# A relational graph layer on one core: a drain of GpSimd between its last gather and its part of the batch norm

## The chip, the cores and the metric

One Trainium2 chip, one core. The metric is device time in microseconds (us) of one execution of the program. The engines are TensorE (PE; its weight loads PEld), VectorE (DVE), ScalarE (ACT), GpSimd (POOL) and SyncE (SP), which here only issues DMAs.

## The reference

50,000 edges, sorted by their target node `dst`, carry a message from `src` through the weight matrix of their relation (8 relations, 256 x 256 each). The messages are summed per node (3,125 nodes), normalized over the nodes per feature (batch norm with `gamma` and `beta`), added to `x`, and normalized over the features per node.

```python
all_h = jnp.einsum('ni,rio->nro', h, weight)
msg = all_h[src, rel]
agg = jax.ops.segment_sum(msg, dst, num_segments=h.shape[0])
mean = jnp.mean(agg, axis=0)
var = jnp.mean(jnp.square(agg - mean), axis=0)
out = (agg - mean) * jax.lax.rsqrt(var + BN_EPS) * gamma + beta
# and then
x = _layernorm(x + out, axis=-1)
```

## The kernel before

The edges go in 391 chunks of 128. For each chunk GpSimd gathers the 128 rows of `x` that the edges name (an indirect DMA into one of 16 slots of `rows`, line 284), VectorE builds a 0/1 matrix `select` from the edges' targets and relations (line 533), TensorE sums rows into a window of nodes and relations with two products (`sum_chunk`, line 748, into `sums`), and VectorE adds the window into the ring `ring` (line 539). Between the sums TensorE multiplies finished parts of the ring, 128 nodes at a time, with the weights (`project`, line 717, into `proj`), and ScalarE copies the result into `agg_t`, feature-major: two halves of 128 features on the partitions, nodes along the row (line 353). VectorE takes the statistics of each piece of 128 nodes there (line 508).

Everything is written out by hand: each engine has its own program and engines meet at semaphores. GpSimd's program has four parts in this order. First the constants and 16 gathers. Then a branch on a flag (line 301): its usual side runs a loop of 23 rounds with 16 gathers each and then the last 23 gathers; its other side, for inputs whose edges do not fit the windows, isn't executed here. Then, behind the end of the branch, GpSimd's share of the batch norm (lines 322 to 327): for each half it waits for `bn_ready` and applies scale and shift to its pieces, given in `POOL_PIECES` as ranges of node tiles. The first half has the tiles 4 to 9, 10 to 14, 15 to 19 and 20 to 24, the second 15 to 19 and 20 to 24. Last its share of the layer norm (lines 329 to 332): the tiles 12, 16, 17, 19 and 21, each after `ln_shift_ready`.

ScalarE does the other pieces of the batch norm (line 369), among them the tiles 0 to 3 of the first half. `bn_ready` comes from VectorE: it counts up behind `bn_shift` (line 522), which follows the statistics of the last node tile, and these follow TensorE's last projection. Then TensorE goes through the 25 tiles in order, turns each half of a tile of `agg_t` back to node-major (line 828, or line 826 together with an addition of `x` for the tiles in `PE_ADDS`, which are 1, 3, 6, 8, 13, 14, 18, 20 and 23), and waits for the affine piece that holds the tile. VectorE adds `x` (line 646) and takes statistics (line 651), ScalarE, GpSimd and VectorE normalize the tiles into `z`, and SP stores `z` in six sets (`SETS`, line 264) and two last pieces (lines 268 and 269), in order, each after the tiles in it are done.

Of the kernel before, what the change touches and what calls it, by code (L numbers as in the profile page):

```python
# [75 lines left out]
def build(nc, x, src, dst, rel, weight, gamma, beta, out):  # L76
    with ExitStack() as ctx:
# [146 lines left out]
        def set_of(t):  # L224
            return next(g for g, (first, end) in enumerate(SETS) if t < end)
# [47 lines left out]
        @block.gpsimd  # L273
        def _(pool):
            pool.memset(ident[:, :], 0.0).then_inc(consts, 1)
            pool.wait_ge(consts, 1)
            pool.affine_select(out=ident[:, :], in_=ident[:, :], compare_op=ALU.not_equal, fill=1.0,
                               base=0, pattern=[[-1, P]], channel_multiplier=1).then_inc(consts, 1)
            pool.iota(lattice[:, :, :], pattern=[[REL_STRIDE, RELS], [1, WINDOW]], base=0, channel_multiplier=0,
                      allow_small_or_imprecise_dtypes=True).then_inc(consts, 1)  # L280
            pool.iota(chunk_no[:, 0, :], pattern=[[P, BLOCKS]], base=0, channel_multiplier=1).then_inc(consts, 1)

            def gather(slot, indices, done, edges=P):
                pool.indirect_dma_start(  # L284
                    out=rows[0:edges, slot, :], out_offset=None, in_=x[:, :],
                    in_offset=bass.IndirectOffsetOnAxis(ap=indices, axis=0)).then_inc(done, 16)

            def gather_part(h, n, last=P):
                for k in range(n):
                    edges = last if k == n - 1 else P  # L290
                    gather(h * PART + k, staged[0:edges, h, k:k + 1], gathered[h * PART + k], edges)


            pool.wait_ge(first_staged, 16)
            gather_part(0, PART)
            for h in range(1, PARTS):
                pool.wait_ge(stage_loaded[h], 1)
                gather_part(h, PART)
            pool.wait_ge(flag_ready, 1)
            bad = pool.value_load(violations[0:1, 0:1], min_val=0, max_val=1)  # L300
            with pool.If(bad < 1):
                with pool.Fori(1, PHASES) as i:  # L302
                    for h in range(PARTS):

                        pool.wait_ge(stage_loaded[h], i + 1)
                        pool.sem_inc(part_started, 1)
                        gather_part(h, PART)
                for n in range(-(-REST // PART)):
                    pool.wait_ge(stage_loaded[n % PARTS], PHASES + 1 + n // PARTS)
                    left = REST - n * PART  # L310
                    gather_part(n % PARTS, min(PART, left), LAST_EDGES if left <= PART else P)
            with pool.Else():
                pool.iota(lattice_tile[:, :, :], pattern=[[REL_STRIDE, RELS], [1, P]], base=0, channel_multiplier=0,
                          allow_small_or_imprecise_dtypes=True).then_inc(g_lattice, 1)
                for g in range(GROUPS):
                    with pool.Fori(g * GROUP * CHUNKS, (g + 1) * GROUP * CHUNKS) as n:
                        pool.wait_ge(g_staged, n + 1)
                        pool.sem_inc(part_started, 1)
                        gather(0, staged[:, 0, 0:1], g_gathered[g])


            for h in range(HALVES):
                pool.wait_ge(bn_ready, h + 1)
                for first, end in POOL_PIECES[h]:
                    part = agg_t[:, h, NODE_0 + first * P:NODE_0 + end * P]
                    pool.tensor_scalar(part, part, bn_scale[:, h:h + 1], bn_shift[:, h:h + 1],  # L326
                                       ALU.mult, ALU.add).then_inc(pool_affined[h], 1)

            for t in POOL_NORMS:
                pool.wait_ge(ln_shift_ready, 1 + set_of(t))  # L330
                pool.tensor_scalar(z[:, t, :], z[:, t, :], ln_rs[:, t:t + 1], ln_shift[:, t:t + 1],  # L331
                                   ALU.mult, ALU.add).then_inc(pool_normed, 1)
# [113 lines left out]
        def _(dve):  # L446
# [78 lines left out]
            with dve.If(bad < 1):  # L525
# [34 lines left out]
                with dve.Fori(0, PHASES) as i:  # L560
                    _, places = nc.values_load_multi_w_load_instructions(  # L561
                        place[0:1, bass.ds(i * PHASE, PHASE)], engines=(mybir.EngineType.DVE,),
                        min_val=0, max_val=RING - 1, skip_runtime_bounds_check_because="masked with RING - 1")

                    away = (i + RING_TILES - 1) & (RING_TILES - 1)
                    fold_margin(i, i * PHASE, (away + RING_TILES - 1) // RING_TILES)
                    for k in range(PHASE):
                        c = i * PHASE + k
                        if k == PHASE // 2:
                            dve.wait_ge(tile_cleared, i + 2)  # L570
                        if k == 4:
                            for o in range(HALVES):
                                dve.wait_ge(agg_copied[o], i + 1)
                                measure(o, i, i * P, P)

                        dve.wait_ge(multiplied, c + LOOKAHEAD - SEL_SLOTS + 1 + PHASE)
                        build_select(c + LOOKAHEAD, k + LOOKAHEAD)
                        add_window(c, k, places[k])
                _, places = nc.values_load_multi_w_load_instructions(
                    place[0:1, PHASES * PHASE:CHUNKS], engines=(mybir.EngineType.DVE,),  # L580
                    min_val=0, max_val=RING - 1, skip_runtime_bounds_check_because="masked with RING - 1")
# [270 lines left out]
```

## Time and profile before

| | us |
|---|---|
| median of 3 runs | 540.25 |
| lowest and highest | 538.78 and 540.55 |
| the profiled execution's own time | 539.27 |
| its span in the trace | 537.4 |
| GpSimd busy | 380.0 (71% of the span) |
| TensorE busy | 449.6 (84%) |
| VectorE busy | 313.4 (58%) |
| ScalarE busy | 100.3 (19%) |
| the 391 gathers, busy | 371.0 |
| last gather begins | 492.91 |
| GpSimd's first affine piece begins | 504.78 |

A share of busy time is a mean over stages with different limits. The chain that ended last tells which work the end waited for. "Idle before" is the time in which the engine did nothing ahead of an instruction, with what ended it. Register, branch, semaphore and similar instructions are not counted as busy and have no rows of their own.

### The profile page before, as it was taken

How to read it: one execution, taken by the hardware profiler on the slowest of the kernel's cores; microseconds unless marked ns; L12 is line 12 of the kernel's file. 1: busy time of each engine (PE TensorE's matmuls, PEld its weight loads, DVE VectorE, ACT ScalarE, POOL GpSimd, SP SyncE). 2: the span in 40 equal slices, each digit the busy share in tenths (PEclk: the TensorE clock that was granted, in tenths of full speed). 3: DMA queues.
4: the chain of work that ended last, by engine and by line, in shares of the span. 5: the costliest groups of instructions: out<-in, count | busy, mean ns of one | idle time of the engine just before them, and what ended most of it. 6: DMA issues, size and time to landing. Idle time of an engine off the chain costs nothing.

```text
span 537.4 us, 12107 instructions
## 1 busy us (share of the span) xinstructions
PE 449.6 (84%) x3338; PEld 411.4 (77%) x3338; DVE 313.4 (58%) x1009; ACT 100.3 (19%) x210; POOL 380.0 (71%) x410
## 2 busy tenths in 40 slices
PE   2888988988988988988988988888988988989681
PEld 1888977887987877877887877777777887889670
DVE  7566665555556565565565565566465565455494
ACT  6022022022022022022012112112111111100352
POOL 6777777777777777777777777777777777775301
PEclk9999999988989999999988999999998988999986
DMA  8494333333333333333333333333333333333025
GB/s 246 120 294 152 107 103 103 106 107 101 104 107 105 103 104 107 104 103 106 107 104 102 106 107 102 103 107 107 103 102 107 106 102 104 107 106 88 5 71 169
DMA packets 29544, 60.48 MB, mean 113 GB/s; under 512 B 7552, under 2 KB 17036, under 8 KB 29532
## 3 DMA queue, kind: packets, MB, share of 16 engines
q0 software_dynamic: 18768, 51.23, 32.8%
q1 hardware_dynamic: 10350, 8.90, 5.3%
q10 hardware_dynamic: 414, 0.20, 0.1%
q8 instruction: 7, 0.11, 0.1%
q14 instruction: 5, 0.04, 0.0%
HBM read 57.10 MB, written 3.20 MB: 112 GB/s over the span
## 4 chain that ended last, share of the span: by engine, by line
POOL 40%; issue 24%; PE 22%; DVE 7%; DVEq 3%; ACT 1%; DMA 1%; POOLq 0%; ACTq 0%
POOL rows L284 40%; PE sums L748 11%; PE proj L717 10%; DVEq L561 2%; DVE ring L539 1%; DVE ln_stats L651 1%; ACT z L441 1%; DVE ring L550 1%; DMA rows<-in_x,staged 1%; DVE z L646 1%; DVE ring L552 1%; DVE select L533 1%; DVEq L550 0%; PE proj L736 0%; POOLq L302 0%
## 5 line engine op out<-in xcount | busy, mean ns | idle before, releaser
L284 POOL DMA_INDIRECT rows<-in_x,staged x391 | 371.0, 949 | 121.0 <-issue 115.7
L748 PE MATMUL sums<-select,rows 128*128 128x128 f32 x1564 | 267.6, 296 | 63.0 <-DVE select L533 32.0
L748 PEld LDWEIGHTS sums<-select,rows 128*128 128x128 f32 x1564 | 213.5, 198 | 97.5 <-issue 49.8
L539 DVE TENSOR_TENSOR ring<-ring,sums 128x256 f32 x391 | 165.0, 422 | 155.5 <-PE sums L748 151.5
L717 PE MATMUL proj<-ring,w_sb 128*128 (+1 forms) x1664 | 250.4, 282 | 0.7 <-DVE ring L552 0.7
L717 PEld LDWEIGHTS proj<-ring,w_sb 128*128 128x128 f32 x1664 | 221.9, 198 | 0.9 <-DVE ring L552 0.9
L533 DVE TENSOR_SCALAR select<-lattice,key 128x128 f32<-128x128 f32 x391 | 122.4, 313 | 9.2 <-DVE ring L552 5.8
L350 ACT ACTIVATE staged<-source 128x4 int32 (+1 forms) x97 | 19.7, 205 | 344.5 <-PE sums L748 344.4
L397 ACT ACTIVATE ring<-zeros 128x2048 f32 x23 | 43.9, 1910 | 0.0
L550 DVE TENSOR_TENSOR ring<-ring (+1 forms) x24 | 10.2, 426 | 39.4 <-issue 39.4
L353 ACT ACTIVATE agg_t<-proj 128x128 f32 (+1 forms) x52 | 14.4, 277 | 68.5 <-PE proj L717 68.5
L508 DVE BATCH_NORM_STATS2 stats<-agg_t (+2 forms) x56 | 13.4, 279 | 5.1 <-ACT agg_t L353 5.0
L331 POOL TENSOR_SCALAR z<-z,ln_rs,ln_shift 128x256 f32<-128x256 f32 x5 | 2.7, 555 | 15.9 <-DVE ln_shift L669 15.9
L326 POOL TENSOR_SCALAR agg_t<-agg_t,bn_scale,bn_shift 128x640 f32<-128x640 f32 (+1 forms) x6 | 5.3, 892 | 11.5 <-DVE bn_shift L522 11.5
L828 PE MATMUL sums<-ident,agg_t 128*128 128x128 f32 x32 | 6.1, 305 | 3.7 <-DVEq L640 2.9
L552 DVE TENSOR_SCALAR ring<-zeros 128x256 f32 (+1 forms) x24 | 7.3, 303 | 0.8
L828 PEld LDWEIGHTS sums<-ident,agg_t 128*128 128x128 f32 x32 | 4.4, 156 | 4.3 <-issue 3.1
L651 DVE BATCH_NORM_STATS2 ln_stats<-z 128x6 f32<-128x256 f32 x16 | 6.5, 409 | 1.4 <-PE proj L826 1.4
L646 DVE TENSOR_TENSOR z<-z,sums 128x256 f32<-128x256 f32 x16 | 6.5, 407 | 1.0 <-PE sums L828 1.0
L441 ACT ACTIVATE z<-z,ln_shift,ln_rs 128x256 f32<-128x256 f32 x10 | 5.8, 594 | 2.4 <-DVE ln_shift L669 2.4
L700 PE MATMUL turned<-ident,src_f 128*128 128x128 f32 (+1 forms) x4 | 1.1, 390 | 5.7 <-ACT src_f L344 5.7
L700 PEld LDWEIGHTS turned<-ident,src_f 128*128 128x128 f32 (+1 forms) x4 | 0.7, 203 | 6.0 <-issue 6.0
(78 smaller groups left out, 70.5 us busy)
## 6 DMA issues: line engine op xcount, KB each, us to landing
rows<-in_x,staged POOLq DMA_INDIRECT x391, 2.8
z<-in_x SPq DMA_DIRECT2D x1, 3072.0 KB
w_sb<-in_L_gnn_weight SPq DMA_DIRECT2D x1, 2048.0 KB
out<-z SPq DMA_DIRECT2D x3, 640.0 KB
out<-z SPq DMA_DIRECT2D x1, 512.0 KB
out<-z SPq DMA_DIRECT2D x1, 384.0 KB
out<-z SPq DMA_DIRECT2D x1, 256.0 KB
src_rows<-in_src ACTq DMA_DIRECT2D x1, 192.0 KB
```

The source lines that it names most:

```text
L284: pool.indirect_dma_start(out=rows[0:edges, slot, :], out_offset=None, in_=x[:, :], in_offset=bass.IndirectOffsetOnAxis(ap=indices, axis=0 ...
L350: act.activation(staged[:, h, :], source[:, bass.ds(column, PART)], ACT.Copy).then_inc(stage_loaded[h], 1)
L353: act.activation(agg_t[:, o, bass.ds(column, count)], proj[:, o, 0:count], ACT.Copy).then_inc(done, 1)
L397: act.activation(ring[:, :, :, bass.ds(((i + RING_TILES - 1) & (RING_TILES - 1)) * P, P)], zeros[:, None, None, :].to_broadcast([P, HALVES ...
L508: return dve.bn_stats(stats[:, o, bass.ds(slot, 1), :], agg_t[:, o, bass.ds(column, count)])
L533: dve.tensor_scalar(select[:, k % SEL_SLOTS, :, :], lattice[:, :, :], key[:, bass.ds(c, 1)], None, ALU.is_equal).then_inc(selected, 1)
L539: dve.tensor_tensor(ring[:, :, :, bass.ds(at, WINDOW)], ring[:, :, :, bass.ds(at, WINDOW)], sums[:, k % SUM_SLOTS, 0:DIM].rearrange("p (h ...
L550: dve.tensor_tensor(to, to, of, ALU.add).then_inc(margin_added, 1)
L552: dve.tensor_scalar(of, zeros[:, None, None, 0:WINDOW].to_broadcast([P, HALVES, RELS, WINDOW]), 0.0, None, ALU.add).then_inc(margin_folded, 1)
L646: dve.tensor_tensor(z[:, t, :], z[:, t, :], row_slot(t), ALU.add).then_inc(z_ready, 1)
L717: last = pe.matmul(proj[:, o, 0:P], w_sb[:, r, h, o * P:(o + 1) * P], ring[:, h, r, bass.ds(at, P)], start=(m == 0), stop=(m == STEPS // 2 ...
L748: last = pe.matmul(sums[:, k % SUM_SLOTS, h * P:(h + 1) * P], rows[:, k, h * P:(h + 1) * P], select[:, k % SEL_SLOTS, :, :].rearrange("p r ...
```

## The change

One line is added to GpSimd's program, behind the end of the branch and ahead of the loop over the halves. `drain` is an instruction in GpSimd's own program; it names no tile and no semaphore, and by its name it is over once the work given to the engine before it is done. Both sides of the branch reach it, once per execution. Nothing else differs; later lines have numbers one higher.

```diff
@@ -319,6 +319,7 @@
                         gather(0, staged[:, 0, 0:1], g_gathered[g])
 
 
+            pool.drain()
             for h in range(HALVES):
                 pool.wait_ge(bn_ready, h + 1)
                 for first, end in POOL_PIECES[h]:
```

## Rows read from the trace of the kernel before

**Rows 1.** The page: span, busy times, and the chain that ended last.
```profile
span 537.4 us, 12107 instructions
...
PE 449.6 (84%) x3338; PEld 411.4 (77%) x3338; DVE 313.4 (58%) x1009; ACT 100.3 (19%) x210; POOL 380.0 (71%) x410
...
POOL 40%; issue 24%; PE 22%; DVE 7%; DVEq 3%; ACT 1%; DMA 1%; POOLq 0%; ACTq 0%
```

**Rows 2.** Groups by line, GpSimd: busy us, mean ns, idle before and its releasers.
```profile
L284 POOL DMA_INDIRECT rows<-in_x,staged x391 | 371.0, 949 | 121.0 <-issue 115.7 <-ACT staged L350 3.0 <-DMA staged<-in_src 2.3
...
L326 POOL TENSOR_SCALAR agg_t<-agg_t,bn_scale,bn_shift 128x768 f32<-128x768 f32 x1 | 1.0, 984 | 11.0 <-DVE bn_shift L522 11.0
```

**Rows 3.** The waits of the whole span: us in total, times, longest us.
```profile
POOL rows L284 <- issue: 115.7, 380, 0.3
```

**Rows 4.** Timeline of GpSimd from 490: start us, us, what, idle before.
```profile
492.91 0.91 POOL L284 DMA_INDIRECT rows<-in_x,staged  x1 [0.30 <-issue]
504.78 3.55 POOL L326 TENSOR_SCALAR agg_t<-agg_t,bn_scale,bn_shift 128x768 f32<-128x768 f32 x4 [10.97 <-DVE bn_shift L522]
508.82 1.73 POOL L326 TENSOR_SCALAR agg_t<-agg_t,bn_scale,bn_shift 128x640 f32<-128x640 f32 x2 [0.49 <-DVE bn_shift L522]
523.11 0.55 POOL L331 TENSOR_SCALAR z<-z,ln_rs,ln_shift 128x256 f32<-128x256 f32 x1 [12.55 <-DVE ln_shift L669]
...
528.10 1.09 POOL L331 TENSOR_SCALAR z<-z,ln_rs,ln_shift 128x256 f32<-128x256 f32 x2 [1.09 <-DVE ln_shift L669]
```

**Rows 5.** The chain that ended last, in order of time: start us, us, what.
```profile
487.91 3.71 DMA rows<-in_x,staged
491.66 0.71 PE sums L748 x4
...
498.24 7.43 PE proj L717 x64
...
508.76 0.50 ACT agg_t L369
509.26 0.04 issue
509.31 0.33 PE sums L828
```

**Rows 6.** Timeline of GpSimd at the start, around the opening barrier.
```profile
0.33 0.12 POOL L842 MEMSET const-uint8-127<- 128x1 uint8 x1
0.74 0.20 POOL L275 MEMSET ident<- 128x128 f32 x1 [0.29 <-POOLq L842]
```

**Rows 7.** DMA: code queues, gather landing, and GB/s from 493 to 505 in 40 slices.
```profile
q8 instruction: 7, 0.11, 0.1%
q14 instruction: 5, 0.04, 0.0%
...
rows<-in_x,staged POOLq DMA_INDIRECT x391, 2.8
...
GB/s 0 218 205 14 0 208 65 0 0 0 0 0 0 0 0 0 0 0 0 0 0 0 0 0 0 0 0 0 0 0 0 0 0 0 55 0 0 0 55 0
```

**Rows 8.** Timeline of TensorE: the last sums, and the transposes of tiles 4 and 5.
```profile
496.23 0.61 PE L748 MATMUL sums<-select,rows 128*128 128x128 f32 x4
...
512.53 1.06 PE L828 MATMUL sums<-ident,agg_t 128*128 128x128 f32 x4
```

**Rows 9.** Line 326: what its engine waited for, and who waited for it.
```profile
  DVE bn_shift L522: 11.5, 2
who waited for it (us, times):
busy tenths in 40 slices 0000000000000000000000000000000000000300
```

**Rows 10.** Timeline of SP from 529: the last two sets.
```profile
529.26 0.37 SPq L264 DMA_DIRECT2D out<-z  x1
530.09 0.37 SPq L264 DMA_DIRECT2D out<-z  x1
```

## The prediction

> **What bounds the kernel now.** I read the page first: its span, its busy shares and the chain that ended last [rows 1]. GpSimd holds 40% of that chain with the gathers of line 284, and the 24% called issue is mostly the short gap ahead of each of them. The groups by line [rows 2] say the same as a sum: 391 gathers of 949 ns are 371.0 us, with 121.0 us idle ahead of them, 115.7 of it 0.30 us at a time. That is 391 x 1.25 = 489 us of a span of 537.4. So until the last gather the kernel runs at GpSimd's pace. After it stands a tail of 537.4 - 493.8 = 43.6 us, and the change stands at the start of that tail.
>
> The timeline of GpSimd [rows 4] shows the place. The last gather begins at 492.91 and is recorded for 0.91 us, to 493.82. The next recorded work of GpSimd is its first piece of the batch norm at 504.78, with 10.97 us idle before it, released by VectorE's `bn_shift` of line 522. The reader is to see that this gap is no cost of GpSimd: it waits there for the statistics. The chain [rows 5] shows what those wait for. It leaves GpSimd at 487.91 with a DMA piece, goes to TensorE, spends 7.43 us from 498.24 in the last 64 projection matmuls, and reaches line 369 on ScalarE and then TensorE's transposes at 509.31. From there on no piece of the chain is GpSimd's.
>
> **The change part by part.** It removes nothing and moves nothing. It adds one drain on GpSimd, executed once, behind the last gather (and behind the end of the branch at line 301) and ahead of the wait for `bn_ready`. No other engine gets an instruction or a wait. On GpSimd, the work queued behind the drain is six pieces of the affine (line 326) and five normalizations (line 331); it issues no DMA after this place. SP waits for the five normalizations when it stores; TensorE waits for the six pieces.
>
> Term 1, the drain's own execution with nothing outstanding. The trace has no record of a drain, but at its start GpSimd passes the opening barrier between the last constant memset and `ident` [rows 6]: 0.33 + 0.12 = 0.45 to 0.74, that is 0.29 us for everything there. I take that as the price of an idle drain at most.
>
> Term 2, what it waits for. The lower bound is nothing: the last gather's record is over at 493.82. The middle bound is GpSimd's own pace: a gather occupies it 1.25 us from start to start, so what is left of the last one behind its record is at most 0.34 us (492.91 + 1.25 = 494.16), if gathers don't overlap. The upper bound is the landing of the data. The median from issue to landing is 2.8 us, and the chain has one DMA piece of 3.71 us [rows 5, 7]. From the start of the last gather that is 492.91 + 3.71 = 496.62. The DMA row of the stretch from 493 to 505 has the last software traffic in its fifth and sixth slice of 0.3 us, so up to about 495.1, and TensorE begins its last pair of sums at 496.23, which it can't do before the data is there [rows 7, 8]. So the drain ends between 493.8 and 496.9 (496.62 + 0.29). I take 494.5, nearest to GpSimd's own pace, since the chain gives no row in which GpSimd waits for data it asked for.
>
> [...]
>
> The cover. The drain would have to last past 504.78 - 0.29, so over 10.7 us, before anything of GpSimd's starts later. The value that I take uses 0.7 us of that and the upper bound 3.1 us. And behind it stands a second cover: the first piece (984 ns, tiles 4 to 9 of the first half) is done at 505.76, and TensorE first reads it in the group of four transposes at 512.53 (tiles 4 and 5; tiles 0 to 3 come from ScalarE's piece) [rows 8]. That is 6.8 us more. The six pieces as a whole have no one waiting for them in the trace: the list of who waited is empty [rows 9]. So a drain costs the path nothing until it lasts 10.97 + 6.8 = 17.7 us, and the kernel's sum is 0.
>
> The sum: the profiled execution took 539.27 us, its span 537.4 and 1.9 around it. Plus 0 gives 539.3. The median of the three runs before is 540.25, 1.0 above the profiled one, and a median after should scatter like it (538.78 to 540.55). I forecast 540.1, near the median.
>
> **The rivals.** First, the long drain: GpSimd's drain waits for something far slower than the last gather, for example for a clean-up of the whole queue of 391 gathers. It decides from 17.7 us on, and each us beyond delays TensorE's tile 4 and the tail by one. For a loss of 0.3% (1.6 us) it would need 19.3 us. Taken as 20 ns of clean-up for each of 391 gathers it would be 7.8 us and hidden; at 60 ns each it would be 23.5 us, +5.8, so 545.9. Against it: the trace has no gap on GpSimd with gathers behind it that is not accounted for by a semaphore, and 380 of the gathers have the gap of 0.3 us that nothing explains further [rows 3]. Nothing supports such a price.
>
> Second, slower through the code. GpSimd's tail is longer by one instruction, and its fetches of code (q8 and q14 together have 12 packets over the span [rows 7]) may fall at another place. Before the affine this is covered as above. It decides ahead of the last two normalizations: they end at 528.10 + 1.09 = 529.19, SP issues the store that needs them at 529.26 and the next one at 530.09 [rows 4, 10]. With 0.37 us for the first issue, the slack there is 530.09 - 529.63 = 0.46 us. A fetch priced like one landing, 2.8 us, would then cost 2.3 us: 540.1 + 2.3 = 542.4. For it: the tail has no other cover of GpSimd that thin. Against it: one instruction in a tail of some twenty shifts a boundary with a chance of a few per cent only.
>
> Third, faster or slower through the pace of the gathers: 391 intervals of 1.25 us weigh so much that 4 ns on each make 1.6 us. If the placement of the program changed that interval, the time would be 538.5 or 541.7. Against it: the loop's code stands before the drain, so I see no reason that favours either sign.
>
> Fourth, the change does not do what it says: the drain returns at once because the gathers count as done when handed over. The time is the forecast's, and only the length of the drain would tell it apart.
>
> **How the numbers follow.** The forecast of no effect, with the fourth rival in it: 0.90. The long drain 0.02, the code 0.04, the pace 0.02 for each sign. About 0.3% is what a measurement of this kernel can tell from no change; the three runs alone are 0.33% apart, so a share of 0.03 of the forecast falls out of that bound on each side. Faster by over 0.3%: 0.02 + 0.03 = 0.05. Slower: 0.02 + 0.04 + 0.02 + 0.03 = 0.11, of which I give 0.02 back, since the pace rival reaches 0.3% only at its end: 0.09. The same: 0.86. The range that holds 8 in 10 is the scatter of the runs before widened a little on each side: 538.4 to 541.9. The bounds of the unknown cost add nothing to it, since both are hidden.
>
> **What would show it.** In the profile after, the last gather should again start near 493 and the first affine near 505, released by `bn_shift`, with about 11 us idle before it or the drain recorded within that gap; if recorded, it should end before 497. The chain should not contain GpSimd after the last gather. A first affine piece that is released by "issue" or by the queue, or starts over 0.3 us after `bn_shift`, refutes the first cover; a wait of TensorE's line 828 or 826 for line 326 refutes the second; another interval than 1.25 us of the gathers points to the third rival, and a gap ahead of line 331 that no `ln_shift` ends points to the second.

## The result, and the profile after

| | before | after |
|---|---|---|
| median of 4 runs, us | 539.88 | 535.84 |
| lowest and highest | 538.78 and 540.55 | 535.53 and 536.59 |
| the profiled execution | 539.27 | 536.59 |
| its span | 537.4 | 534.8 |

The ratio is 0.9927, with a 95% interval of 0.9914 to 0.994: 4.0 us faster. I had forecast 540.1 us, with 538.4 to 541.9 as the range, and gave "faster by over 0.3%" a chance of 0.05. The forecast was wrong: its sum was no change, and the kernel became faster.

The page of the kernel after shows no part of this gain among its busy times:

```profile
span 534.8 us, 12108 instructions
...
POOL 40%; issue 24%; PE 23%; DVE 7%; DVEq 3%; ACT 1%; DMA 1%; POOLq 1%; ACTq 0%
...
L284 POOL DMA_INDIRECT rows<-in_x,staged x391 | 371.1, 949 | 121.0 <-issue 115.4
```

The gathers are as long as they were [rows 2], and the chain [rows 1] has one share more, 1% of GpSimd's queue. The timeline of GpSimd after answers to [rows 4]:

```profile
492.93 0.91 POOL L284 DMA_INDIRECT rows<-in_x,staged  x1 [0.30 <-issue]
505.53 3.56 POOL L327 TENSOR_SCALAR agg_t<-agg_t,bn_scale,bn_shift 128x768 f32<-128x768 f32 x4 [11.69 <-DVE bn_shift L523]
...
529.26 1.09 POOL L332 TENSOR_SCALAR z<-z,ln_rs,ln_shift 128x256 f32<-128x256 f32 x2 [1.09 <-DVE ln_shift L670]
```

The last gather starts 0.02 us later than before, and all that follows is late too: the first affine piece by 0.75 us, the last two normalizations by 1.16. The first 0.75 come from a gather whose data was slower to land, 4.28 us where [rows 5] has 3.71:

```profile
489.19 4.28 DMA rows<-in_x,staged
```

That gather stands ahead of the last one, and of the added drain. A kernel without an added drain (the one with three more gathers, below) has its first affine piece at 505.61, as late as here, so such a lateness comes without the drain too. Yet the span is 2.6 us shorter. The gain lies behind the last normalization, where my prediction had looked for nothing. The instructions of line 77, which are the closing barrier of the program and stand in the engines' queues (a "q" behind the engine), show it. Columns: engine and operation, count, duration in ns (min, median, max), first and last start in us. Before:

```profile
L77 PEldq DRAIN  x1: 1273/1273/1273, 524.8 to 524.8; - x1
L77 POOLq DRAIN  x1: 9167/9167/9167, 528.0 to 528.0; - x1
L77 ACTq DRAIN  x1: 631/631/631, 529.5 to 529.5; - x1
L77 DVEq DRAIN  x1: 901/901/901, 529.5 to 529.5; - x1
...
L77 SPq DRAIN  x1: 7/7/7, 533.4 to 533.4; - x1
L77 SPq EVENT_SEMAPHORE  x1: 17/17/17, 537.4 to 537.4; - x1
```

After:

```profile
L77 POOLq DRAIN  x1: 1221/1221/1221, 529.2 to 529.2; - x1
...
L77 SPq DRAIN  x1: 7/7/7, 534.5 to 534.5; - x1
...
L77 SPq EVENT_SEMAPHORE  x1: 17/17/17, 534.7 to 534.7; - x1
```

Each kernel ends with a drain of every engine and a semaphore at which they meet. Before, GpSimd's drain lasts 9.17 us from 528.0 and so ends at 537.2, 8.0 us behind GpSimd's last instruction (529.19). SP has seen its stores land by 533.4 and then waits. After, GpSimd's closing drain ends at 530.4, 0.1 us behind its last instruction, and SP's stores are what comes last. The waits of SP from 530 on give the difference (us in total, times, longest us), before:

```profile
SPq L77 <- PEq L77: 4.0, 1, 4.0
SPq L77 <- DMA out<-z: 1.7, 1, 1.7
```

and after:

```profile
SPq L77 <- DMA out<-z: 1.7, 1, 1.7
...
SPq L77 <- PEq L77: 0.2, 1, 0.2
```

The wait of 4.0 us has shrunk to 0.2, so 3.8 us are gone from the end; with the tail 1.1 us later (the drain of SP at 534.5, not 533.4) the span of these two executions fell by 2.6. The medians fell by 4.0, and the interval of the ratio, which is 3.2 to 4.6 us, holds the 3.8. The row names TensorE's queue, but TensorE's drain was over at 524.8 + 1.3 = 526.1. GpSimd's ended at 537.2, and SP's semaphore comes 0.2 us behind that, at 537.4: the wait was for GpSimd, and the name isn't the one that came last.

And the 8.0 us have moved to the place of the added drain. The one instruction of line 322 after:

```profile
L322 POOLq DRAIN  x1: 22434/22434/22434, 479.4 to 479.4; - x1
```

The record starts while 12 gathers are not yet done, so its length is not the drain's own. Its end is 479.4 + 22.4 = 501.8, 8.0 us behind the end of the last gather (493.84), and 3.7 us before the first affine piece. So the drain is dear and hidden there, and the closing one, which had been dear and exposed, is cheap.

### The profile page after: what moved, and what is told of

Same layout as the page of the kernel before. It is cut to its first block, busy times and chain, and to the rows that moved or that the text cites. A ratio compares the mean times of both kernels' runs of the same rounds, so it can differ in the third digit from the quotient of the medians.

```text
span 534.8 us, 12108 instructions
## 1 busy us (share of the span) xinstructions
PE 450.0 (84%) x3338; PEld 412.6 (77%) x3338; DVE 311.3 (58%) x1009; ACT 100.3 (19%) x210; POOL 380.1 (71%) x410
## 4 chain that ended last, share of the span: by engine, by line
POOL 40%; issue 24%; PE 23%; DVE 7%; DVEq 3%; ACT 1%; DMA 1%; POOLq 1%; ACTq 0%
POOL rows L284 40%; PE sums L749 11%; PE proj L718 10%; DVEq L562 2%; DVE ring L540 1%; DVE ln_stats L652 1%; ACT z L442 1%; DMA rows<-in_x,staged 1%; DVE ring L551 1%; DVE ring L553 1%; DVE z L647 1%; DVE select L534 0%; DVEq L551 0%; POOLq L322 0%; PE proj L827 0%
## 5 line engine op out<-in xcount | busy, mean ns | idle before, releaser
L534 DVE TENSOR_SCALAR select<-lattice,key 128x128 f32<-128x128 f32 x391 | 120.3, 308 | 9.2 <-DVE ring L553 5.9
```

Source lines behind the costliest of these rows:

```text
L534: dve.tensor_scalar(select[:, k % SEL_SLOTS, :, :], lattice[:, :, :], key[:, bass.ds(c, 1)], None, ALU.is_equal).then_inc(selected, 1)
```

## The experiments

My theory after the result: the first drain behind the gathers costs GpSimd 8.0 us, and the change pays this at a place with 11 us of cover instead of at the end. The rivals: the place or the following work matters; it is the wait for data; or the price is another at another place. A second question was what the price depends on.

**A later drain.**

```diff
-            pool.drain()
             for h in range(HALVES):
 ...
+            pool.drain()
             for t in POOL_NORMS:
```

> The same drain, but behind GpSimd's six affine pieces and ahead of its first normalization. In the kernel before, GpSimd idles there from 510.55 to 523.11 (12.55 us). My theory now: the first drain behind the gathers costs about 8.0 us wherever it stands (before: the closing drain ends 8.0 us after the last normalization; after: the added drain ends 8.0 us after the last gather), and the gain of 4 us is that cost taken off the end of the program. Then this one is over at about 518.6, is hidden as well, and the time is that of the changed kernel, 535.8 (535 to 537), with a closing drain that ends within 0.1 us of the last normalization. Rival: the gain comes from what follows the gathers closely (the affine pieces, the code's place); then a drain 17 us later would give less, up to nothing (539.9).

Measured: 536.65 us, ratio 0.9935 (0.9915 to 0.9954). The added drain and the closing one:

```profile
L329 POOLq DRAIN  x1: 9813/9813/9813, 509.7 to 509.7; - x1
```
```profile
L77 POOLq DRAIN  x1: 1225/1225/1225, 529.9 to 529.9; - x1
```

It ends at 519.5, again 8.0 us behind GpSimd's last work (509.73 + 1.74 = 511.47), though the record of the last gather was over 17 us before that (494.6). The gain is the same within the intervals. Neither the place nor the affine matters, only that the drain is covered.

**Waiting for the data without a drain.**

```diff
+                for k in range(PHASE):
+                    pool.wait_ge(gathered[k], 16 * (PHASES + (REST - k + PHASE - 1) // PHASE))
```

> No drain; instead GpSimd waits on the 16 semaphores of the gathers behind its last gather, until every row has landed. Theory of a drain that does work of its own for past gathers: a wait on their data replaces nothing of it, the closing drain again ends 8.0 us after the last normalization, and the time is that of before, 539.9 (539 to 541). Rival: what counts is that GpSimd is idle or has seen its data land before it goes on; then the time falls to 535.8 and the closing drain is short.

Measured: 539.65 us, ratio 0.9993 (0.9983 to 1.0003).

```profile
L77 POOLq DRAIN  x1: 9167/9167/9167, 527.0 to 527.0; - x1
```

The closing drain is the same to the nanosecond. A wait for the rows replaces nothing of it: the 8.0 us are spent by a drain, and not by a wait for data.

**Between two normalizations, where nothing covers it.**

```diff
             for t in POOL_NORMS:
+                if t == 19:
+                    pool.drain()
```

> The drain between GpSimd's normalizations of tiles 17 and 19. There it has no cover: it begins behind tile 17 at about 527.0 and by its 8.0 us is over at 535.0, tiles 19 and 21 follow to 536.1, and the store of their set is issued at 536.2 and not at 529.3, with the two behind it in SP's order. The last store lands 6.9 us later than before less what the DMA queue gives back (0 to 0.5), and in exchange the end of the program no longer waits 4.0 us for the closing drain: 539.9 + 6.9 - 4.0 - 0.3 = 542.5, range 541.5 to 543.5. Rival: what the end waited for before was not the drain's 8 us, and a drain here simply adds (547 or more) or is hidden (under 540).

Measured: 544.47 us, ratio 1.0084 (1.0065 to 1.0104). Timeline of GpSimd:

```profile
527.67 1.10 POOL L333 TENSOR_SCALAR z<-z,ln_rs,ln_shift 128x256 f32<-128x256 f32 x2 [2.25 <-DVE ln_shift L671]
536.91 1.10 POOL L333 TENSOR_SCALAR z<-z,ln_rs,ln_shift 128x256 f32<-128x256 f32 x2 [8.14 <-issue]
```

The gap of 8.14 us is as expected and the time isn't: 2.0 us above my 542.5 and outside of my range. 1.8 of them stand in the first row: tile 17 is over at 528.77 here, and at 527.00 in the profile before, from which I had taken it. The tail's place differs from one execution to the next, and the granted clock of TensorE goes with it. The stretch from 506 to 518 (columns: window, length, busy us of PE, PEld, DVE, ACT and POOL, granted clock, DMA share, GB/s), before and here:

```profile
506.00:518.00 12.00, 8.36 (x45) 7.32 (x46) 8.98 (x31) 5.37 (x11) 4.07 (x5) 0.86 0.02 4
```
```profile
506.00:518.00 12.00, 8.65 (x41) 7.37 (x39) 7.25 (x26) 4.13 (x9) 4.81 (x6) 0.72 0.01 3
```

Read 1 us at a time, the clock in this stretch is 1.00 or 0.50, with 0.65 twice before and 0.59 once here where it changes: about 3.4 us at 0.50 before (between 510 and 514), about 6.8 here (between 509 and 516), and none (1.00 throughout) in the kernel that waits for the data, where tile 17 is over at 525.92. TensorE had idled 2.93, 2.95 and 2.93 us ahead of its first transpose in the three. That transpose is also 0.73 us later here than before. A single profile was a poor base for a number of this size. That both directions occur, 0.7% faster with cover and 0.8% slower without, settles that the price is GpSimd's time and that the place decides what it costs.

**Ahead of the last 23 gathers, and in every round.** The first has one drain behind 368 gathers, the second 22 drains, the first behind 32 and the others behind 16.

```diff
+                pool.drain()
                 for n in range(-(-REST // PART)):
```

> The drain stands behind 368 of the 391 gathers, ahead of the last 23, where GpSimd's pace sets the end, and nothing hides it. Theory A, a cost for each gather since the last drain (8.0 us / 391 = 20.4 ns each): the drain holds GpSimd 7.5 us, the closing drain has 23 gathers left, 0.5 us, and is hidden under the last stores; the time is 535.8 + 7.5 less what the last buffers' slack gives back (about 1), so 542 to 544. Theory B, a fixed cost of the first drain behind any gather: 8.0 us here and 8.0 us again in the closing drain, so 539.9 + 8 less that slack, 546 to 549.

```diff
                 with pool.Fori(1, PHASES) as i:
                     for h in range(PARTS):
 ...
                         gather_part(h, PART)
+                    pool.drain()
```

> A drain at the end of each of the 22 rounds of the gather loop, 16 gathers each. Theory A (20.4 ns for each gather): each holds GpSimd 0.33 us plus what a drain breaks off of the pipeline, 0.1 to 0.4 us, so 22 x 0.4 to 0.7 = 10 to 16 us more than the changed kernel, 545 to 552, and a short closing drain (39 gathers, 0.8 us). Theory B (fixed 8.0 us): 22 x 8 = 176 us more, above 700.

Measured: 542.07 us, ratio 1.0042 (1.0029 to 1.0055), and 609.06 us (one execution, like every time from here on that has no ratio). The gap behind 368 gathers, and the closing drain with 23 left:

```profile
472.68 0.95 POOL L284 DMA_INDIRECT rows<-in_x,staged  x1 [6.86 <-issue]
```
```profile
L77 POOLq DRAIN  x1: 3114/3114/3114, 535.6 to 535.6; - x1
```

Of the 6.86 us 0.30 are there in any case, so the drain held GpSimd 6.6 us, and not the 7.5 of 20 ns for each gather; and with 23 gathers left the closing drain ends 2.0 us behind the last normalization, not 0.5, and is hidden (SP waits 0.2 us for it). In the second kernel, nearly every round began with a gap like this one:

```profile
142.40 0.95 POOL L284 DMA_INDIRECT rows<-in_x,staged  x1 [3.62 <-issue]
```

That is 3.3 us for 16 gathers, 22 times, 73 us. Both theories fall: a fixed 8.0 us is refuted by both kernels, 20.4 ns for each gather by the second, which I had put at 545 to 552.

**Wait first, then drain, in every round.**

```diff
                         gather_part(h, PART)
+                    for k in range(PHASE):
+                        pool.wait_ge(gathered[k], (i + 1) * 16)
+                    pool.sem_inc(part_started, 1)
+                    pool.drain()
```

> As with a drain in each round, but GpSimd first waits until the data of all 16 gathers of the round has landed. If a drain itself waits for the data, its 3.3 us hold the landing (about 2 us from the end of the gather's record) and the sum stays about 3.3 to 3.8, gap 3.6 to 4.1 us. If the drain's work comes on top of the wait, the gap is 0.3 + 2 + 3.3 = 5.6 us, and the time 22 x 2 = 44 us above the 609 of a drain in each round.

Measured: 633.31 us, 24 above the kernel with 22 drains, half of what the second theory said. The drains alone:

```profile
L311 POOLq DRAIN  x22: 1357/1357/2689, 46.4 to 560.2; - x22
```

Once the data has landed, a drain after 16 gathers takes 1.36 us. What a drain right behind the gathers takes is read from its own record, here the one ahead of the gather at 142.40 in the kernel with 22 drains:

```profile
L308 POOLq DRAIN  x1: 15006/15006/15006, 126.3 to 126.3; - x1
```

It ends at 141.3, 2.5 us behind the record of the gather before it (138.8), and the next gather starts 1.1 us after that, where 0.3 are there in any case. So of the 3.3 us that a drain held GpSimd 2.5 are the drain, and in about 0.8 more the next gather had not begun; I take those for the way through the loop's end. (The 0.1 to 0.4 us for this in my expectation of the 22 drains came from no run.) With the wait, GpSimd waits 2.0 us, drains for 1.36 and starts again after 1.3: a gap of 4.64 us, which neither theory had (3.6 to 4.1, and 5.6). My second one had counted the landing twice, and both took the start of the next round for part of the drain. The wait and the drain one after the other are 3.3 us, and the drain alone is 2.5: part of its work is done while the last data lands. In the changed kernel the landing is not seen, since 8.0 us of work last longer than it (2.8 us in the median from issue to landing).

**Half of the rows.** The kernel with 22 drains, with 64 rows in each gather of the loop.

```diff
-                    edges = last if k == n - 1 else P
+                    edges = last if k == n - 1 or last == P // 2 else P
 ...
-                        gather_part(h, PART)
+                        gather_part(h, PART, P // 2)
+                    pool.drain()
```

> As with a drain in each round, but each gather of the loop takes 64 rows and not 128 (the other rows of a slot keep older values, so that part of the gathering is left out). Instructions the same, rows half. If a drain's cost is by gather instructions or fixed, the gap ahead of each round stays 3.6 us (0.3 of it as always); if it is by rows (descriptors), the part of it that grows with the count halves: with 42 ns for each gather (from 16 and 32) 0.67 of 3.3 us is such a part, so 3.3; if all of the gap were by rows, 2.0.

Measured: 587.47 us. From one gather to the next across a drain it is 4.26 us, of which 1.20 are the new pace: 3.1 us against 3.3. The drain ends 2.2 us behind the last gather's record, against 2.5. From the end of a gather's record it is 1.9 us until the data has landed with 128 rows (2.8 us in the median from issue less 0.95) and 1.6 with 64 (2.5 less 0.90), so that says little; it needed a kernel in which the landing is out of the way (below).

**More counts.** One kernel has drains after 48, then 64, 96 and 160 more gathers, one after 240 and then 128, one after 384:

```diff
+                with pool.Fori(1, 3) as i:
 ...
+                pool.drain()
+                with pool.Fori(3, 7) as i:
 ...
```

> Drains inside the gather loop after 48, then 64, 96 and 160 more gathers. So far a drain right behind a gather held GpSimd 3.3 us after 16 gathers (in 21 of 22 rounds), 4.0 after 32, 6.6 after 368. A straight line through 16 and 368 (9.2 ns for each gather) gives here 3.6, 3.8, 4.1 and 4.7 us. A line through 16 and 32 (42 ns each) with a ceiling (a ring of fixed size that fills up) gives 4.7, 5.3, then 6.6 to 8 for the last two. A cost of where a ring stands and not of how many went before gives values in no order of the counts. In all 16 to 25 us more than before: 552 to 561.

> The same with 240 and then 128 gathers. Straight line: 5.4 and 4.4 us. Ceiling: both 6.6 to 8. The closing drain stands 23 gathers later, as in the kernel with the drain ahead of the last 23, where it ended 1.9 us behind the last normalization: 1.9 again, and hidden under the last stores.

> The drain after 384 of 391 gathers, behind which seven are left. Straight line: 6.7 us (368 gave 6.6). If what is paid depends on where in some ring the count stands, 384 may lie anywhere between 6.6 and the 8.0 of 391, or away from both. The closing drain has 7 gathers: under 1.9 us behind the last normalization by any theory in which the count matters, 1.9 again if it is a fixed part.

Measured: 562.23 us (I had put it at 552 to 561), 544.33 and 544.65 us. The closing drains ended 2.0 us behind the last normalization in the first two and 0.7 us in the third, with 23 and 7 gathers left. What each drain held GpSimd (the interval across it less 1.25 us), and when the drain was over, counted from the end of the last gather's record:

| gathers since the last drain | 16 | 32 | 48 | 64 | 96 | 128 | 160 | 240 | 368 | 384 |
|---|---|---|---|---|---|---|---|---|---|---|
| held, us | 3.3 | 4.0 | 4.7 | 6.0 | 8.6 | 3.5 | 5.6 | 4.3 | 6.6 | 7.9 |
| drain over after, us | 2.5 | 3.1 | 4.0 | 5.3 | 7.9 | 3.1 | 5.1 | 3.7 | 6.1 | 7.4 |

Neither a line nor a ceiling: 96 cost more than 384, and 128 as little as 16. From 64 to 96 and from 368 to 384 the slope is the same 0.08 us for each gather. That looks like a saw: a cost that climbs with the count, falls back and climbs again. Closing drains don't hold any landing, so the next kernels used those.

**More gathers behind the last one, and no drain.** If the saw started anew at a multiple of about 99, a few gathers of no use behind the last one would bring the whole gain.

```diff
+                pool.wait_ge(multiplied, PHASE + PHASES * PHASE + PHASE)
+                for k in range(7, PHASE):
+                    gather(k, staged[:, 3, 0:1], gathered[k])
```

(The kernel with three more has `range(13, PHASE)`.)

> The kernel before, no drain added, but nine more gathers behind the last one, into slots that are free, whose rows nobody reads (they cost GpSimd 9 x 1.25 = 11.3 us up to about 505.1, just at the start of its affine pieces, which have 6.8 us of slack). The drains seen so far behind a gather held GpSimd 3.3 us after 16, 4.0 after 32, 4.7 after 48, 6.0 after 64, 8.6 after 96, 3.5 after 128, 5.6 after 160, 4.3 after 240, 6.6 after 368, 7.9 after 384 gathers: a saw, 0.08 us for each gather, that starts anew about every 99 gathers. By the saw 391 stand at about 94 to 97, and 400 at 4 to 7: the closing drain ends 0.4 to 0.7 us behind the last normalization instead of 8.0, and the program ends with its stores: 535.8 (535 to 537), as with the added drain. Rival, a cost that grows with the count or is fixed: the closing drain takes 8.0 us or more, and the time is 539.9 or above.

> The same with three more gathers, 394 in all. By the saw this is 97 to 100, just before or at the point where it starts anew: if before, the closing drain ends 8.2 to 8.3 us behind the last normalization and the time is that of before, 539.9 to 540.3; if it has started anew, under 0.5 us and 535.8. Rival (more gathers behind the loop help by themselves, for example by keeping GpSimd busy): half of the gain of nine or the same gain.

Measured: 540.95 us with nine, ratio 1.0018 (1.0008 to 1.0029), and 539.53 us with three, ratio 1.0003 (0.9991 to 1.0015). The closing drains, nine and then three:

```profile
L77 POOLq DRAIN  x1: 9902/9902/9902, 527.7 to 527.7; - x1
```
```profile
L77 POOLq DRAIN  x1: 9422/9422/9422, 527.6 to 527.6; - x1
```

The expectation for nine was wrong: no new start at 400. From 391 to 394 to 400 gathers the drain grows by 0.25 and 0.48 us, 82 ns for each gather, and SP's wait with it (4.0, 4.3 and 4.8 us). For three more, the drain ends 8.27 us behind the last normalization, as the first branch of that expectation said.

**Where the saw starts anew.** One drain in the loop, so that 103, 119, 135 or 215 gathers lie ahead of the closing one.

```diff
-                with pool.Fori(1, PHASES) as i:
+                with pool.Fori(1, 18) as i:
 ...
+                pool.drain()
+                with pool.Fori(18, PHASES) as i:
```

(17, 16 and 11 in place of 18 for the others.)

> A drain inside the loop, so that 103 gathers lie between it and the closing drain. The closing drain has so far lasted 1.17 us plus 0.6 with 7 gathers since the last drain, 1.9 with 23, 8.0 with 391 and none before, 8.2 with 394, 8.7 with 400: 0.08 us for each gather, along a line on which 391 stand at about 98 and 400 at 107. Expected here 1.17 + 8.5 = 9.7 us. If the line had been broken by the drain itself, anything else.

> 119 gathers between the drain and the closing one. If the saw starts anew between 107 and 119, the closing drain falls to 1.17 + 1 to 2 us (2.2 to 3.3); if it goes on without a tooth (then the values behind 128, 160 and 240 gathers have another reason), 1.17 + 9.8 = 11.0 us.

> 135 gathers. Saw: 16 gathers above the value with 119, so 1.3 us more: 3.4 to 4.6 us. No tooth: 12.3 us.

> 215 gathers. By a saw of about 99: 17 past its second start, 1.17 + 1.4 = 2.6 us (2 to 3.5). A cost that stays at a ceiling once it is reached: 9.7 us or more. A straight line: 18.8 us.

Measured (times 549.65, 543.31, 542.48 and 543.53 us), the closing drain in this order, with 7 gathers left from the kernel above ahead of them:

```profile
L77 POOLq DRAIN  x1: 1799/1799/1799, 537.3 to 537.3; - x1
```
```profile
L77 POOLq DRAIN  x1: 9647/9647/9647, 537.9 to 537.9; - x1
```
```profile
L77 POOLq DRAIN  x1: 2942/2942/2942, 535.9 to 535.9; - x1
```
```profile
L77 POOLq DRAIN  x1: 4256/4256/4256, 535.1 to 535.1; - x1
```
```profile
L77 POOLq DRAIN  x1: 2787/2787/2787, 536.1 to 536.1; - x1
```

All four durations are what the saw said. A closing drain with nothing left over lasts 1.22 us here (it starts with two normalizations to go). Less that, and divided by 82 ns, the durations are worth so many gathers:

| gathers since the last drain | 7 | 23 | 103 | 119 | 135 | 215 | 391 | 394 | 400 |
|---|---|---|---|---|---|---|---|---|---|
| drain, us | 1.80 | 3.11 | 9.65 | 2.94 | 4.26 | 2.79 | 9.17 | 9.42 | 9.90 |
| worth | 7 | 23 | 103 | 21 | 37 | 19 | 97 | 100 | 106 |
| difference | 0 | 0 | 0 | 98 | 98 | 196 | 294 | 294 | 294 |

The differences are 0, 1, 2 and 3 times 98. So 98 gathers' worth goes at a time: a drain behind 103 gathers still pays for all of them, one behind 119 for 21. No gap shows where it goes: behind the third gather no two starts in the kernel before lie more than 1.33 us apart. What is left is paid for at 82 ns a gather by the next drain. The kernel before happens to stand at 97, near the top of the saw.

The drains inside the loop of these four kernels weren't used to find this, and test it. They stand behind 176, 256, 272 and 288 gathers, so 78, 60, 76 and 92 are left, and 82 ns for each gives 6.4, 4.9, 6.2 and 7.5 us. They are over 6.4, 5.0, 6.3 and 7.6 us behind the last gather's record. The one behind 288 gathers, and the gather ahead of it, whose record ends at 366.1:

```profile
L308 POOLq DRAIN  x1: 22496/22496/22496, 351.2 to 351.2; - x1
```
```profile
365.15 0.95 POOL L284 DMA_INDIRECT rows<-in_x,staged  x1 [0.30 <-issue]
```

The second row of the table above fits as well, to 0.1 us, from 44 gathers left upwards (240 leave 44, 160 leave 62, 96 leave 96). With 16, 32 and 128 gathers (16, 32 and 30 left) the drain is over 0.5 to 1.2 us later than 82 ns for each gives. With 16 the landing of the data is in it, since a drain behind landed data took 1.36 us; for the other two that is likely but not shown.

**Half of the rows, no added drain.**

```diff
-                    edges = last if k == n - 1 else P
+                    edges = last if k == n - 1 or last == P // 2 else P
 ...
-                        gather_part(h, PART)
+                        gather_part(h, PART, P // 2)
```

> No drain added; each of the 352 gathers in the loop takes 64 rows and not 128 (that part of the gathering is left out). If the saw counts gather instructions, 391 of them stand where they stood, and the closing drain ends 8.0 us behind the last normalization. If it counts rows (descriptors), they are worth 39 + 352 / 2 = 215 full ones, 215 - 2 x 99 = 17, and it ends 1.4 us behind (0.5 to 2.5), hidden under the stores. The gathers' pace is 1.20 us instead of 1.25, so the whole is about 17 us shorter either way: 522, or 518 without the wait for the drain.

Measured: 519.62 us, and the closing drain

```profile
L77 POOLq DRAIN  x1: 5492/5492/5492, 512.1 to 512.1; - x1
```

is worth 52 full gathers, neither 97 nor 17. So the number of rows matters, and it isn't the only measure: the expectation of 1.4 us had taken it as that, and 4.3 were measured. What the saw counts stays open. It may count instructions, with a lower price for a gather of 64 rows: of 97 left the last 23 are full, and the other 74 would have cost 32 ns each (an estimate from the 5.49 us). Or it may count something for which 64 rows do not weigh just half as much as 128.

## Why the prediction was wrong

**What bounds the kernel.** Right up to the last gather and in the tail until 531. The part after it I left out: the stores' data had moved by 533, the DMA engines and all compute engines are idle from 533 to 537.4, and I took the span's end as given. The wait of SP for 4.0 us at line 77 stands in the trace of the kernel before (shown above).

**Term 1, the price of a drain.** Mis-sized: 0.29 us, from the opening barrier, where GpSimd has gathered nothing yet. "The trace has no record of a drain" was false. There are two of GpSimd's, not in the timeline of busy instructions but among those of the queue: one in the opening barrier,

```profile
L842 POOLq DRAIN  x1: 188/188/188, 0.3 to 0.3; - x1
```

and the closing one of 9.17 us. The nearest row was the second, the same instruction on the same engine behind the same gathers. With its 8.0 us the cover would still have held (10.7 us), and the sum would still have been 0. But the row stands at the end of the span, and would have led to the wait there.

**Term 2, what it waits for.** The range of 493.8 to 496.9 for its end missed the 501.8 that was measured. I had bounded it by the landing of the data; the runs showed 8.0 us of work, which a wait for the data doesn't replace. The gathers' traffic is over at about 495.1 in the trace before [rows 7], 1.3 us past the recorded end of the last gather at 493.82, and the drain's end is at neither of the two.

**The cover.** Right: 10.97 us before the first affine, 11.69 after, and the drain ended 3.7 us ahead of it. The second cover wasn't needed. The list of who waits was right as well.

**The sum.** This is the step that failed: "It removes nothing and moves nothing". That was true of the program's text and false of its time. The added drain takes pending work off the closing one, which fell from 9.17 to 1.22 us, and with it SP's wait for it, from 4.0 to 0.2 us. I had put this term at nothing without a reason; it is -3.8 us.

**The rivals.** The long drain came near in its price: "20 ns of clean-up for each of 391 gathers" is 7.8 us, and 8.0 was measured. That is luck: the runs showed 82 ns for each of 97 gathers that are left, not 20 for each of 391. I called it hidden and stopped, without asking who had paid it before. For slower code, for another pace of the gathers (1.25 us in both) and for a drain that returns at once there is nothing in the traces. (The queues q8 and q14 that I took for GpSimd's fetches of code are called instruction there, with 7 and 5 packets before and after alike; whose they are the trace doesn't say.) No rival of mine was a gain by the removal of a wait at the end.

Two slips without effect on a number. The loop of gathers has 22 rounds (16 + 22 x 16 + 23 = 391), not the 23 of the description ahead of the prediction. And the last software traffic in [rows 7] is in the sixth and seventh slice, not the fifth and sixth; its end at about 495.1 is right.

## What to carry to other kernels

Follow the chain to the last instruction of the span, the closing barrier and its drains included, and ask of each engine when its queue was done. A drain on GpSimd behind many gathers can have a price of microseconds (8.0 us here) that someone pays: put it where GpSimd waits for others anyway. Before a wait or a flush is costed as an addition, look for the later one that it makes cheaper.

## What the runs showed of the hardware

In these kernels a drain of GpSimd lasts 82 ns for each gather of 128 rows that is left over, up to 8.7 us (106 left), and this leftover falls by 98 gathers' worth at a time. Right behind a few gathers it lasts longer, 2.5 us behind 16, where it lasts 1.36 us once their data has landed. A drain's work and the landing of data overlap: right behind 391 gathers the drain took 8.0 us, and 17 us later it took 8.0 us too.

The other engines' closing drains are shorter: in the trace before 7 ns for SP, 631 for ScalarE, 901 for VectorE and 1273 for TensorE, against 9167 for GpSimd.

Where the leftover is kept, and why it falls by 98 gathers' worth, no run here looked into. Two of the expectations suppose a ring, and two put a descriptor for each row; no run shows either.
